# Batch 0's image rows taken first, image patches moved in among the text chunks, and scatter rows of 832 bytes

## What was changed

Batch 0's image work comes first: the host lays out batch 0's pixels and patch features a second time (`pixels0`, `features0`), 24 matmuls with those 36 columns make its image rows, and keys, values, gates and the first states follow from them. The nine patch tiles are cut into 36 parts of six matmuls, of which four come ahead of the chunk loop and 32 inside its first nine half-turns. The chunks go in the order 3 to 9, 2, 0, 1, 10, so that the text comes first. Norms, squares and the split of the expert weights are put into the half-turns by tables. Rows of the scatter table take 208 numbers (832 bytes) instead of 195 (780 bytes); the last 13 are zero and are not read back. Waits and loads follow the new order.

```diff
-EARLY = (0, 1, 2, 5, 6)
-LATE = (3, 4, 7, 8)
-DROW = D + 3
+DCOLS = D + 3
+DROW = D + 16
...
-PATCH_BANK = (0, 1, 5, 6)
-PROJ_BANK = (4, 7, 2, 3)
-LN_GROUPS = (range(9, 17), range(17, 25), range(25, 33), range(33, 41), EARLY, LATE)
+PATCH_BANK = (2, 3)
+PROJ_BANK = (4, 6, 5, 7)
+IMAGES = 3
+ORDER = (3, 4, 5, 6, 7, 8, 9, 2, 0, 1, 10)
+LN_GROUPS = (range(12, 20), range(20, 28), range(28, 36), range(36, 41), range(8, 12), range(0, 8))
+STATS_TURN = (None, None, 3, 7, 10, 11)
+PART = 6
+PARTS_OF_PATCH = 24 // PART
+READ_TURN = (0, 2, 3, 4, 5, 6, 7, 8, 9)
+PARTS_IN_TURN = (3, 4, 3, 4, 3, 4, 3, 4, 4)
+EXPERTS = (0, 1, 6, 7, 2, 3, 4, 5)
+UNIT_TURN = (4, 4, 5, 7, 7, 8, 10, 10, 11, 11, 12, 12, 13, 13, 13, 14, 14, 14, 15, 15, 15, 16, 16, 16, 17, 18, 19, 21)
...
 # ScalarE, in every half-turn t
+            def turn(t):
+
+                if t:
+                    add_norm(turn_norms(t))
+                if t < PTILES:
+                    squares(t)
+                if 0 < t <= PTILES:
+                    std_patch(t - 1)
+                if t in STATS_TURN:
+                    std_text(STATS_TURN.index(t))
+                for n in turn_units(t):
+                    high(n)
...
 # TensorE
+            def patches(n):
+
+                for _ in range(n):
+                    p, part = divmod(next(part_n), PARTS_OF_PATCH)
+                    i, j = p // 3, p % 3
+                    if part == 0:
+                        pe.wait_ge(s_img[min(j, 1) if i == 0 else i + 1], 16)
+                        if p >= 2:
+                            pe.wait_ge(s_patout, p - 1)
+                    for k in range(PART * part, PART * part + PART):
+                        dr, s, c = k // 6, k // 3 % 2, k % 3
+                        ins = pe.matmul(bank[PATCH_BANK[p % 2]][:, 0:193], imgT[:, 2 * i + dr, j + s, c, :], wcT[:, k, :],
+                                        start=(k == 0), stop=(k == 23))
+                    if part == PARTS_OF_PATCH - 1:
+                        ins.then_inc(s_pat, 1)
...
+            pe.wait_ge(s_img0, 16)
+            for k in range(24):
+                ins = pe.matmul(bank[0][0:NPATCH, 0:193], img0[:, k, :], wcT[:, k, :], start=(k == 0), stop=(k == 23))
+            ins.then_inc(s_pat0, 1)
...
                 last.then_inc(s_o, 1)
-                if c + 1 < CHUNKS and nt(c + 1) > 2:
-                    turn(c + 1, 1)
...
+                if 2 * i < len(PARTS_IN_TURN):
+                    patches(PARTS_IN_TURN[2 * i])
+                if i + 1 < CHUNKS and nt(i + 1) > 2:
+                    turn(i + 1, 1)
...
+                if 2 * i + 1 < len(PARTS_IN_TURN):
+                    patches(PARTS_IN_TURN[2 * i + 1])
...
 # VectorE, in every half-turn t
+            def turn(t):
+
+                if 1 < t <= PTILES + 1:
+                    patch_norm(t - 2)
+                if t in READ_TURN:
+                    patch_read(READ_TURN.index(t))
+                if 0 < t <= PTILES:
+                    patch_var(t - 1)
+                if t in STATS_TURN:
+                    stats1(STATS_TURN.index(t))
+                if t - 1 in STATS_TURN:
+                    scale1(STATS_TURN.index(t - 1))
...
             mask(0)
-            for c in range(CHUNKS):
-                for n in turn_units(2 * c):
+            for i in range(CHUNKS):
+                turn(2 * i)
+                for n in turn_units(2 * i):
                     low(n)
...
```

More of the change, by code:

```diff
@@ L29 @@
 CHUNK = 16
-HEAD_S = 3 * CHUNK
 CT_TILES = CHUNK // TQ
@@ L105, in link, with build @@
         self.wait()
[L108 removed]
+def build(nc, pixels, bands, pixels0, features0, text, W, bias, attn_w, par, norm_w, router_w, gu_w, down_w, consts, out):
     with ExitStack() as ctx:
@@ L140, in build @@
         wraw = at("wraw", [P, WCOLS, D], F32, r_gh)
-        aw = at("aw", [P, 3584], F32, r_gh)
+        r_wd = r_w + NE * 3 * 2 * DE * 4
+        wcT = at("wcT", [P, 24, 193], F32, r_wd)
+        aw = at("aw", [P, 3584], F32, r_wd + 18528)
+        img0 = at("img0", [P, 24, NPATCH], F32, r_wd + 32864)
+        sqjunk = at("sqjunk", [P, CH, 16, 32], BF16, r_wd + 18528)
+        nsti = [at(f"nsti{c}", [DH, 2, AC], F32, r_wd + 27648 + 1664 * c) for c in range(IMAGES - 1)]
+        crowi = [at(f"crowi{c}", [P, XC], F32, r_wd + 30976 + 800 * c) for c in range(IMAGES)]
         wkT = aw[0:DH, 0:1024].rearrange("p (m f) -> p m f", m=2)
@@ L239, in build @@
         xT = [at("xT0", [DH, 2, 512], F32, r_xT0), at("xT1", [DH, 2, 512], F32, r_gh)]
-        tmp = [at(f"tmp{i}", [P, D], F32, r_xT0 + 2048 + 768 * i) for i in range(2)]
+        x0 = at("x0", [P, D], F32, r_hres + 3840)
+        x0n = at("x0n", [P, D], F32, r_hres + 4608)
+        t0 = at("t0", [NPATCH, D], F32, r_hres + 5376)
+        h0 = at("h0", [NPATCH, D], F32, r_hres + 6144)
+        h0n = at("h0n", [NPATCH, D], F32, r_hres)
+        tmp = [sb(f"tmp{i}", [P, D]) for i in range(2)]
         zrow = sb("zrow", [P, DROW])
@@ L340, in of_group, with nt, tile, scattered @@
         def of_group(row, g):
[L342 to L357, removed]
-        def turn_units(t):
-            return range(t * UNITS // TURNS, (t + 1) * UNITS // TURNS)
+            return row[:, LN_GROUPS[g][0]:LN_GROUPS[g][-1] + 1]
+        def nt(i):
+            return min(CT_TILES, TILES - CT_TILES * i)
+        def tile(i, j):
+            return CT_TILES * ORDER[i] + j
+        def scattered(i):
+            return 32 * (i // XBUF)
+        def nst_of(c):
+            return nsti[c - 1] if c < IMAGES else nst[c % 2]
+        def crow_of(c):
+            return crowi[c] if c < IMAGES else crow[c % 2]
+        def rows_bank(c):
+            return bank[5] if c == 1 else bank[6] if c == 2 else bank[7]
+        def turn_units(t):
+            return [n for n in range(UNITS) if UNIT_TURN[n] == t]
+        def turn_norms(t):
+            q, h = (t + 3) // 2, (t + 3) % 2
+            return [tile(q, j) for j in range(2 * h, min(2 * h + 2, nt(q)))] if q < CHUNKS else []
+        def squares_by(p):
+            return 4 * min(p + 1, 3) + 3 * max(0, p - 2)
         def load_results(eng, g):
@@ new lines, in pixels_in, with text_in, main_in, rest_in @@
+            def pixels_in(i, rows, cols):
+                sp.dma_start(imgT[:, rows, cols], pixels[:, rows, cols]).then_inc(s_img[i], 16)
+            def text_in(i, a, b):
+                sp.dma_start(hres3[:, a:b, :], text[:, a - PTILES:b - PTILES]).then_inc(s_txt[i], 16)
+            def main_in(e):
+                sp.dma_start(wa5[:, e, 1].bitcast(F32), gu_w[0:P, e]).then_inc(s_rawm[e], 16)
+            def rest_in(r):
+                if r >= RING:
+                    sp.wait_ge(s_lo, 3 * ((r - RING) // 2) + (r - RING) % 2 + 2)
+                for half in range(2):
+                    sp.dma_start(ring[r % RING][64 * half:64 * half + 64, :], gu_w[P:D, EXPERTS[r // 2], r % 2]).then_inc(s_rawr[r % RING], 16)
@@ L388, in _ @@
[L388 to L396, removed]
+            text_in(2, PTILES, 12)
@@ new lines, in _ @@
+            pixels_in(2, slice(4, 6), slice(0, 4))
+            pixels_in(3, slice(6, 8), slice(0, 4))
+            sp.wait_ge(s_sq, 12)
+            sp.dma_start(band[0][:], bands[:, 2]).then_inc(s_band[2], 16)
+            sp.wait_ge(s_pat, 3)
+            main_in(EXPERTS[0])
+            sp.wait_ge(s_kv, 4 * NH // 2)
+            rest_in(0)
+            rest_in(1)
+            sp.wait_ge(s_sq, 21)
+            sp.dma_start(band[1][:], bands[:, 3]).then_inc(s_band[3], 16)
+            sp.wait_ge(s_pat, 6)
@@ L398, in _ @@
+            main_in(EXPERTS[1])
+            rest_in(2)
+            rest_in(3)
             sp.wait_ge(s_sq, 30)
+            main_in(EXPERTS[2])
+            main_in(EXPERTS[3])
+            for r in range(4, 7):
+                rest_in(r)
             sp.wait_ge(s_pat, PTILES)
[L400 to L408, removed]
+            for e in EXPERTS[4:]:
+                main_in(e)
+            for d in range(3):
+                down_in(d)
+            for r in range(7, 2 * NE):
+                rest_in(r)
@@ L489, in std_text, with add_norm @@
                                      bias=cst[:, C_EPS:C_EPS + 1]).then_inc(s_sd1, 1)
-            def add_norm(g):
-                act.wait_ge(s_r1, g + 1)
-                for t in LN_GROUPS[g]:
+            def add_norm(tiles):
+                for t in tiles:
+                    act.wait_ge(s_r1, 1 + [g for g in range(len(LN_GROUPS)) if t in LN_GROUPS[g]][0])
                     nc.scalar.activation(hres3[:, t, :], hres3[:, t, :], ACT.Identity, scale=a1[:, t:t + 1],
                                          bias=b1[:, t:t + 1]).then_inc(s_h1, 1)
[L497 to L512, removed]
@@ new lines, in _ @@
+            act.wait_ge(s_feat0, 16)
+            for k in range(2):
+                nc.scalar.activation(junk0[:], feat0[:, PFEAT // 2 * k:PFEAT // 2 * (k + 1)], ACT.Square,
+                                     accum_out=p0[:, k:k + 1]).then_inc(s_sq0, 1)
+                act.wait_ge(s_sq0, k + 1)
```

(289 more changed lines are left out.)

536 lines of the change are left out of this document (193 added, 343 removed).

## What the kernel has to compute

```python
h = patches_normed @ W.T + b                      # 36 image positions
h = concatenate([h, txt], axis=1)                 # 164 positions x 32 batches
x = layernorm(h)
k0, v0, g0 = (x @ w_key.T)[0], (x @ w_value.T)[0], sigmoid(x @ w_gate.T)[0]   # batch 0 only
for t in range(164):                              # every batch reads with its own query
    retrieved[t] = q[t] @ fw
    fw = 0.95 * fw + 0.1 * g0[t] * outer(k0[t], v0[t])
h = h + x + retrieved @ w_out.T
xf = rms_norm(layernorm(h))
probs = softmax(xf @ router_w.T); top 2 of 8 experts
h = h + layernorm(h) + sum over the 2 experts of probs_e * down_e(silu(gate_e(xf)) * up_e(xf))
```

## Where the time went without the edit

| what | before |
|---|---|
| median of 3 runs | 621.87 us (620.77 to 622.21) |
| the profiled execution's own time | 624.13 us |
| its span | 622.3 us |
| granted TensorE clock, mean of the span | 0.893 of full speed |
| TensorE matmul busy | 502.3 us (81%) |
| VectorE busy | 363.8 us (58%) |
| ScalarE busy | 296.9 us (48%) |
| GpSimd busy | 186.8 us (30%) |

### Its profile

The page is one execution under the profiler, slowest core; times in us unless marked ns, Lnnn a source line. Parts: engine busy times, 40 slices in busy tenths (PEclk is TensorE's granted clock), DMA queues, the critical chain, the costliest instruction groups (busy, mean ns, idle before and its releaser), DMA issues. The chain is left out here.

```text
span 622.3 us, 12751 instructions
## 1 busy us (share of the span) xinstructions
PE 502.3 (81%) x3132; PEld 470.8 (76%) x3133; DVE 363.8 (58%) x1235; ACT 296.9 (48%) x744; POOL 186.8 (30%) x270
## 2 busy tenths in 40 slices
PE   5899999987884686720799999999999999999400
PEld 2799998875763565610699999999999999999300
DVE  2568744266855556666355666565656565666286
ACT  0368854346463555553244444444444444444262
POOL 0000000005563444555033333333333333333300
PEclk9899998698985979775699999999999999999755
DMA  8982205511231122223222222222222222222299
GB/s 354 435 356 102 103 1 162 194 38 53 71 91 58 66 78 77 78 76 110 50 73 74 71 73 70 76 69 77 71 75 73 74 74 74 74 74 66 87 421 301
DMA packets 52027, 71.62 MB, mean 115 GB/s; under 512 B 18993, under 2 KB 45426, under 8 KB 50466
## 3 DMA queue, kind: packets, MB, share of 16 engines
q1 hardware_dynamic: 39632, 47.93, 24.0%
q0 software_dynamic: 8208, 16.95, 7.6%
q10 hardware_dynamic: 4162, 6.45, 2.8%
HBM read 49.43 MB, written 21.86 MB: 115 GB/s over the span
## 5 line engine op out<-in xcount | busy, mean ns | idle before, releaser
L688 POOL DMA_INDIRECT disp<-xf,posu x82 | 81.8, 998 | 206.7 <-ACT xf L579 181.4
L700 POOL DMA_INDIRECT ydram<-ysb,dnow x89 | 87.3, 981 | 69.4 <-POOL dnow L697 66.4
L1361 DVE TENSOR_TENSOR hh<-sg,bank 128x384 f32<-128x384 f32 x89 | 49.4, 555 | 94.2 <-ACT sg L641 94.2
L641 ACT ACTIVATE sg<-bank 128x384 f32<-128x384 f32 x89 | 43.7, 491 | 114.6 <-PE bank L966 114.6
L962 PE MATMUL bank<-wa,xh 128*128 x178 | 67.7, 380 | 0.0
L966 PE MATMUL bank<-wa,xl 128*128 x178 | 60.5, 340 | 0.0
L964 PE MATMUL bank<-wa,xl 128*128 x178 | 60.4, 340 | 0.0
L963 PE MATMUL bank<-wa,xh 128*128 x178 | 60.2, 338 | 0.0
L965 PE MATMUL bank<-wa,xh 128*128 x178 | 60.0, 337 | 0.0
L868 PE MATMUL pair<-nst,xT 96*128 96x208 f32 x164 | 45.0, 406 | 13.8 <-DVE posu L1264 9.0
L697 POOL COPY dnow<-dest 128x1 uint32 (+1 forms) x89 | 16.3, 184 | 122.5 <-DVE ysb L1371 122.5
(11 more groups left out here) (234 smaller groups left out, 1174.2 us busy)
## 6 DMA issues: line engine op xcount, KB each, us to landing
xs<-disp SPq DMA_DIRECT2D x89, 96.0 KB, 2.0
imgT<-in_pixels SPq DMA_DIRECT2D x4, 1536.0 KB, 17.8
band<-in_bands SPq DMA_DIRECT2D x4, 1536.0 KB, 13.0
yall<-ydram ACTq DMA_DIRECT2D x5, 768.0 KB, 12.9
hres<-in_text SPq DMA_DIRECT2D x1, 3072.0 KB, 33.9
wa<-in_gate_up_w SPq DMA_DIRECT2D x8, 384.0 KB, 8.7
ring<-in_gate_up_w SPq DMA_DIRECT2D x32, 96.0 KB
yall<-ydram SPq DMA_DIRECT2D x4, 768.0 KB, 13.6
```

What stands on the lines that cost most here:

```text
L688: pool.indirect_dma_start(disp, bass.IndirectOffsetOnAxis(ap=posu[c % XBUF][:, 2 * j + k:2 * j + k + 1], axis=0), xfd[c % XBUF][:, j, :], None
L700: pool.indirect_dma_start(ydram, bass.IndirectOffsetOnAxis(ap=dnow[b][:], axis=0), ysb[b][:], None).then_inc(s_ys[b], 16)
L1361: v.tensor_tensor(hh[o][:], sg[o][:], bank[2 * o + 1][:, 0:DE], ALU.mult).then_inc(s_hh, 1)
```

## Timing with the edit

Run time went up by 1.2%.

| what | before | after |
|---|---|---|
| median | 622.18 us (611.92 to 627.77) | 628.74 us (619.57 to 636.43) |
| ratio of after to before, 95% interval | | 1.0125 (1.0081 to 1.0169) |
| profiled execution, its own time | 624.13 us | 632.55 us |
| its span | 622.3 us | 630.5 us |

Both medians are over 26 runs; the ratio goes by undisturbed executions alone. The change makes the kernel slower by 1.25%.

What follows compares the result with a forecast made beforehand. Three stages in series, each with its own limit: patch matmuls on TensorE, the chunk loop, a full expert stage. First scatter 64 us earlier, last 21 us earlier, gives 601 us; wider rows make it 598 us, range 580 to 614.

Steps and rivals of the forecast that it cites:

- A chunk of 14 us that grows to 24 us with patches in it: Chunk loop: 32 patch parts of 2 us fall into 4.5 chunks, each about 24 us instead of 14.2 us.
- the loop's idle time: Chunk loop: TensorE busy about two thirds of the time or less, leaving room for eight of nine patch tiles.
- the sum: Chunk loop: first scatter at 80 us, plus 4.5 x 24 us and 5.75 x 14 us, puts the last at 268.5 us.
- little waiting left: Chunks with patches: 14.3 us of patches, about 8 us of TensorE's own work and little waiting make about 24 us.
- 64 us saved ahead of the loop: Before the loop: only batch 0's columns come first, so the first scatter moves from 143.7 to 80 us.
- The other 5.75 chunks keep 14 us: Rest of the chunk loop: chunks without patches stay at 14 us each.
- Old scatters and wider rows: Chunk loop: VectorE's 5.29 us wait is for old scatters; wider rows may shorten such waits, 601 to about 598 us.
- The strongest way to the other side: Chunk loop: VectorE and ScalarE in lockstep with TensorE, 34 us a patch chunk, about 645 us; slower by over 0.2%: 0.09.

## Looking back

### Why the prediction was wrong

**The main cause.** The loop starts 63.2 us earlier and its first five chunks, the ones that take in the patches, get 70.7 us longer (58.3 to 129.0 us). Moving 64 us of patch matmuls beside the chunks hid next to nothing, since TensorE was already busy for 47.3 of those 58.3 us. With one in six of the in-loop patch matmuls the five chunks took 94.1 us, 34.9 us less: so much is TensorE's patch time itself. With ScalarE's squares cut short and VectorE's read of a patch put ahead of its norm they took 113.8 us, 15.2 us less: this work stands in series with TensorE, which idled 8.2 us less and was busy 7.0 us less with the same matmuls, at a granted clock of 0.99 instead of 0.93. With all of this changed together they took 84.4 us, 44.6 us less, so the two shares overlap by 5.5 us. Of the 26.1 us that remain above the 58.3 us, 14.1 us are the patch matmuls left in the loop; the rest is for the most part TensorE waiting for VectorE, as read from the trace.

**A chunk of 14 us that grows to 24 us with patches in it: this is the step that failed.** The prediction put the patches into "the loop's idle time", 4.5 chunks of 24 us in place of 14.2 us, which adds 44 us. Measured, they added 70.7 us. These 27 us make up nearly all of the miss (628.7 us against 598 us), and they have two halves:

- The chunks before were shorter and fuller than the average that the prediction took for all of them. It went by 14.2 us for a chunk and by TensorE's busy share from 160 to 200 us and from 250 to 300 us. By the boundaries, the first five chunks took 11.7 us each with TensorE at 81%, and the next five 16.1 us with TensorE at 68%. The patches went where there was least to fill: by these rows no more than 11.0 us of matmuls could be hidden there. That is 12.7 us of the 27 us.
- The chunks with patches took more than the sum. It gives 4.5 x 24 + 0.5 x 14 = 115 us for the five, and they took 129.0 us, 14.0 us more; the second one took 34.4 us (86.8 to 121.3 us). TensorE's work in the sum (22 to 23 us a chunk) was about right: with the squares cut short and the patch read first the engine was busy 105.6 us in five chunks that hold 4.5 chunks' worth of patches. What the sum put at next to nothing ("little waiting left") are three waits for the patch bank, 10.1 us in all, ScalarE's squares, up to 4.5 us in a half-turn, and half clock after the two longer waits.

**64 us saved ahead of the loop: right for the loop, wrong for the first scatter.** The prediction hung this gain on the first scatter, at 80 us. The loop began 63.2 us earlier, but the first scatter came at 95.4 us, 48.3 us earlier, since it stands behind the first chunk, which had itself become long (23.6 us, 63.2 to 86.8 us). No gain is lost by that apart from what the longer chunk costs.

**The other 5.75 chunks keep 14 us: nearly right in sum.** The five behind the patches took 73.3 us, 14.7 us each, and 7.0 us less than the same five before. In the profiled execution the stretch up to the first read gave these 7.0 us back. Neither figure is firm: with the patch read first the two stretches took 75.4 and 34.5 us, and with rows of 780 bytes put back 75.6 and 32.9 us.

**Old scatters and wider rows: misread, and no effect.** The wait of 5.29 us that the prediction laid to old scatters stands at an instruction (L1256) that waits for a count of TensorE's rank matmuls; the wait for scatters comes two instructions later (ahead of L1264), and there VectorE did not idle:

```profile
208.48 0.18 PE L878 MATMUL pair<-ecs,onesb 128*128 128x32 bf16 x1
...
215.40 0.22 DVE L1260 TENSOR_REDUCE rankf<-ohm 128x8 f32<-128x64 f32 x1
...
215.65 0.17 DVE L1264 SCALAR_TENSOR_TENSOR posu<-idxf,rankf 128x8 uint32<-128x8 f32 x1
```

So this row held nothing that wider rows could shorten. Put alone into the kernel before, the wider rows gave a ratio of 1.0023 (0.9992 to 1.0055), and the whole change with rows of 780 bytes gave 1.0181 (1.0102 to 1.0260).

**The strongest way to the other side, VectorE and ScalarE in lockstep with TensorE, 34 us for a patch chunk and 645 us: right in kind, too large in size.** One chunk of five took 34.4 us; the average was 25.8 us. The kernel did not need that much to end slower, since the early chunks had been shorter than the sum believed.

### What to carry to other kernels

Before work is moved into another stage's idle time, read the engine's busy time in exactly the stretch that will take the work, not over the loop: here the first five chunks had 11 us free and the stretches behind them 57 us, and the work went to the first five. Not all of the 57 us could have taken it, since the three image chunks at positions eight to ten need the patches; a later place for them was not tried. Then add the work that the other engines do for it in the same turns, in their order, since each hand-over between engines in order can make the next one wait, and a wait of several microseconds also cost TensorE its clock here. An earlier start is worth what it is earlier by, minus what the moved work adds where it lands.

### What the runs showed of the hardware that was not expected

In both kernels some waits on TensorE end several microseconds after the matmul that they wait for, by its record; the rows call them "remote", for a wait that ended on nothing the profile can name. The last matmul of the tenth chunk, its follower on VectorE, and a load on SyncE's queue that waits for the same count, after:

```profile
265.21 0.50 PE L916 MATMUL pair<-crowi,sm 128*128 128x200 f32 x2
```

```profile
275.23 0.74 DVE L1246 SCALAR_TENSOR_TENSOR hres<-pair,lt,hres 128x192 f32<-128x192 f32 x2 [8.64 <-remote]
```

```profile
275.22 0.37 SPq L427 DMA_DIRECT2D wd<-in_down_w  x1
```

Two engines that waited for one event went on within 0.01 us of each other, 9.5 us after the matmul's recorded end (265.7 us), so it was the event that came late and not one of them. The summary of waits of the kernel before has the same for another line, 19.8 us in five waits:

```profile
DVE ohm L1256 <- remote: 19.8, 5, 5.3
```

The first wait ended while GpSimd was issuing scatters, and these five 1.0 to 1.9 us after it had issued a group of eight. Such waits also stand in the chunks with the patches: after the change ScalarE (at 172.2 us) and VectorE (at 175.1 us) went on 3.4 and 3.8 us after the recorded end of their matmuls, and TensorE then waited 2.3 us and 0.9 us for these two engines. The Trainium skill says on its page "Perfetto Trace Analysis", section "Summary: the profiler window per engine type", that a TensorE record's end is an estimate; 9.5 us is more than that alone makes plausible here, where 0.03 us was seen at other times (a transposition that ended at 201.63 us before the change, its copy at 201.66 us). What delays these events was not tried and stays open.
